# The mixer's scaled B and C tiles written batch by batch, and the sums of squares of a pair of heads taken in four column groups

### What does this kernel compute?

```python
value = silu(conv(...))                                  # [4, 1024, 512], 32 heads of 16 channels
bc = einsum('bti,oi->bto', value, W_bc).reshape(Bsz, T, H, 4, N)      # N = 32 states
bc = bc / (sqrt(sum(bc * bc, axis=-1, keepdims=True)) + EPS)
Bz, Bx, Cz, Cx = bc[..., 0, :], bc[..., 1, :], bc[..., 2, :], bc[..., 3, :]
def step(carry, inp):                                    # z, s: [batch, head, state, channel]
    z, s = carry
    S = 1 / (1 + dt * k + dt * dt * A)
    z = S * (z - dt * A * s + dt * (Bz * u))
    s = s + dt * z + dt * (Bx * u)
    y = einsum('bhn,bhnd->bhd', Cz, z) + einsum('bhn,bhnd->bhd', Cx, s)
    return (z, s), y
```

### Which lines change?

The last VectorE instructions of `inputs` and `read_out` write the rotated tiles by batch (for each batch, `i`, then time) where they wrote time outer and batch inner, so that TensorE reads contiguous columns; the first of these writes now waits for both products `m1` and `m2`, since its target overlaps what the second still reads. Neighbouring elements of a write now lie 128 elements apart, one batch after the other. The tile of squares has two buffers, and the sum of squares is taken once for two pieces: four matmuls on the four column groups, two times a step where it was four times two; in a step, the first comes after the third projection, the second after the first batch of `mixed_states`.

```diff
--- before.py
+++ after.py
@@ -370,7 +370,7 @@
         sg = sb("sg", [P, 4, UT])
         xs = sb("xs", [P, 2, DM])
         bc = sb("bc", [P, GP, 4, 2, UT])
-        sq = sb("sq", [P, 2, UT])
+        sq = sb("sq", [P, 2, 2, UT])
         nr = sb("nr", [P, UT])
         pq = sb("pq", [P, 2, UT])
         fb = sb("fb", [P, 2, 2, UT])
@@ -437,6 +437,14 @@
         def turns(v):
 
             return v.rearrange("p (t b) -> p t b", b=B)
+
+        def flat(gp, c):
+
+            return bc[:, gp, c].rearrange("p i t -> p (i t)")
+
+        def late(v):
+
+            return v.rearrange("p (b i t) -> p i t b", b=B, i=2)
 
         xv = x.rearrange("(q r u s) m -> u r s q m", q=2, r=2, s=L)
         x1v = x1.rearrange("(q r u s) m -> u r s q m", q=2, r=2, s=L)
@@ -606,18 +614,18 @@
                                        start=(k == 0), stop=(k == 3))
                 mm.then_inc(ring_full, 1)
 
-            def summed(u, gp, i):
+            def summed(u, gp, half):
 
                 n = GP * u + gp
-                p = 4 * n + i
-                g, first = 2 * gp + i // 2, 2 * (i % 2)
-                pe.wait_ge(sq_ready, p + 1)
-                if i == 0 and n > 0:
+                g = 2 * gp + half
+                pe.wait_ge(sq_ready, 4 * n + 2 * half + 2)
+                if half == 0 and n > 0:
                     pe.wait_ge(nr_root, n)
-                for v in range(2):
-                    c = first + v
-                    mm = pe.matmul(ssp[H * c:H * c + H, 0:UT], sel[:, g, :], sq[:, v, :],
-                                   start=(i < 2), stop=(i >= 2))
+                for i in range(2):
+                    for v in range(2):
+                        c = 2 * i + v
+                        mm = pe.matmul(ssp[H * c:H * c + H, 0:UT], sel[:, g, :], sq[:, i, v, :],
+                                       start=(half == 0), stop=(half == 1))
                 mm.then_inc(sums_done, 1)
 
             def inputs_turned(u, gp):
@@ -628,7 +636,7 @@
                 for v in range(2):
                     for b in range(B):
                         mm = pe.transpose(kp[:, v, b * P:(b + 1) * P],
-                                          turns(bc[:, gp, v].rearrange("p i t -> p (i t)"))[:, :, b], ident[:])
+                                          flat(gp, v)[:, b * P:(b + 1) * P], ident[:])
                     mm.then_inc(bt_full, 1)
 
             def causal_products(u, gp):
@@ -641,8 +649,8 @@
                             for j in range(J):
                                 r = slice(N * j, N * j + N)
                                 mm = pe.matmul(kp[L * i:L * i + L, j, b * L:(b + 1) * L],
-                                               turns(bc[r, gp, v, i, :])[:, :, b],
-                                               turns(bc[r, gp, 2 + v, i, :])[:, :, b],
+                                               flat(gp, v)[r, b * P + i * L:b * P + (i + 1) * L],
+                                               flat(gp, 2 + v)[r, b * P + i * L:b * P + (i + 1) * L],
                                                start=(v == 0), stop=(v == 1), skip_group_check=True)
                 mm.then_inc(k_full, 1)
 
@@ -661,10 +669,10 @@
                             for j in range(J):
                                 r = slice(N * j, N * j + N)
                                 pe.matmul(yp[r, b * L:(b + 1) * L], hpad[r, v, i, b, :],
-                                          turns(bc[r, gp, 2 + v, i, :])[:, :, b],
+                                          flat(gp, 2 + v)[r, b * P + i * L:b * P + (i + 1) * L],
                                           start=(b == 0 and i == 0 and v == 0), stop=False, skip_group_check=True)
                     if b == 0 and more:
-                        summed(un, gn, 3)
+                        summed(un, gn, 1)
                 for v in range(2):
                     for b in range(B):
                         for j in range(J):
@@ -697,9 +705,11 @@
             for gp in range(GP - 1):
                 for i in range(4):
                     projected(0, gp, i)
-                    if gp > 0 or i > 0:
-                        summed(0, gp - (i == 0), (i - 1) % 4)
-            summed(0, GP - 2, 3)
+                    if i == 2:
+                        summed(0, gp, 0)
+                    elif i == 0 and gp > 0:
+                        summed(0, gp - 1, 1)
+            summed(0, GP - 2, 1)
             for u in range(NU):
                 for gp in range(GP):
                     un, gn = (u, GP - 1) if gp == 0 else (u + 1, gp - 1)
@@ -708,15 +718,13 @@
                     if more:
                         projected(un, gn, 0)
                         projected(un, gn, 1)
-                        summed(un, gn, 0)
                     if gp == 0 and u > 0:
                         outputs(u - 1)
                     causal_products(u, gp)
                     if more:
                         projected(un, gn, 2)
-                        summed(un, gn, 1)
+                        summed(un, gn, 0)
                         projected(un, gn, 3)
-                        summed(un, gn, 2)
                     mixed_states(u, gp, more, un, gn)
                     mixed_values(u, gp)
             outputs(NU - 1)
@@ -756,13 +764,13 @@
                 act.wait_ge(ring_full, p + 1)
                 o = ring[:, p % 2, :].rearrange("p (v t) -> p v t", v=2)
                 nc.scalar.copy(bc[:, gp, first:first + 2, i // 2, :], o).then_inc(bc_ready, 1)
-                if p > 0:
-                    act.wait_ge(sums_done, p)
-                nc.scalar.activation(sq[:], o, ACT.Square).then_inc(sq_ready, 1)
+                if p >= 2:
+                    act.wait_ge(sums_done, p // 2)
+                nc.scalar.activation(sq[:, p % 2], o, ACT.Square).then_inc(sq_ready, 1)
 
             def norms(u, gp):
                 n = GP * u + gp
-                act.wait_ge(sums_done, 4 * n + 4)
+                act.wait_ge(sums_done, 2 * n + 2)
                 if n > 0:
                     act.wait_ge(fac_out, 16 * n)
                 nc.scalar.activation(nr[:], ssp[:, 0:UT], ACT.Sqrt).then_inc(nr_root, 1)
@@ -966,9 +974,10 @@
                 other = [mark(V.tensor_tensor(split(m[:]), rows(0, 1, 2 * gp + i), twice(bc[:, gp, 1, i, :]), ALU.mult))
                          for i, m in enumerate((m1, m2))]
                 for i, m in enumerate((m1, m2)):
-                    need(other[i])
-                    V.tensor_tensor(bc[:, gp, 0, i, :], fb[:, i, 1, :], m[:, 1, :], ALU.subtract)
-                    ins = V.tensor_tensor(bc[:, gp, 1, i, :], m[:, 0, :], fb[:, i, 0, :], ALU.subtract)
+                    need(other[1])
+                    V.tensor_tensor(late(flat(gp, 0))[:, i], turns(fb[:, i, 1, :]), turns(m[:, 1, :]), ALU.subtract)
+                    ins = V.tensor_tensor(late(flat(gp, 1))[:, i], turns(m[:, 0, :]), turns(fb[:, i, 0, :]),
+                                          ALU.subtract)
                 ins.then_inc(in_ready, 1)
 
             def read_out(u, gp):
@@ -990,8 +999,10 @@
                 other = [mark(V.tensor_tensor(split(m[:]), rows(1, 1, 2 * gp + i), twice(bc[:, gp, 3, i, :]), ALU.mult))
                          for i, m in enumerate((m1, m2))]
                 for i, m in enumerate((m1, m2)):
-                    need(other[i])
-                    ins = V.tensor_tensor(bc[:, gp, 2:4, i, :], fc[:, i], m[:], ALU.add)
+                    need(other[1])
+                    ins = V.tensor_tensor(bc[:, gp, 2:4].rearrange("p c i t -> p c (i t)")
+                                          .rearrange("p c (b i t) -> p i c t b", b=B, i=2)[:, i],
+                                          split(fc[:, i]), split(m[:]), ALU.add)
                 ins.then_inc(out_ready, 1)
 
             def mask(u, gp):
```

### What does the profiler show before the change?

One profiled execution on the slowest core, in us unless ns is written; L12 is line 12 of the kernel. 1 busy time (PEld: TensorE's weight loads), 2 busy tenths in 40 slices (PEclk: granted clock), 3 DMA queues, 4 the chain that ended last, 5 costly groups with the idle time before them and its releaser, 6 DMA issues. The chain is left out here.

```text
span 3338.3 us, 84244 instructions
## 1 busy us (share of the span) xinstructions
PE 2954.9 (89%) x34360; PEld 2207.6 (66%) x34360; DVE 2063.4 (62%) x7109; ACT 1302.6 (39%) x2246; POOL 286.6 (9%) x227
## 2 busy tenths in 40 slices
PE   5885799999999999999999998698699389999996
PEld 2344577778777787778778876333275156888885
DVE  5445898889999999999899987455532000111110
ACT  3443355444554554455545452233221011333332
POOL 0000000000000000000000000000003700344333
PEclk9887899999999999999999998799869589999998
DMA  6556332543254424442454322200042211787777
GB/s 227 151 156 173 87 94 67 127 103 93 68 128 107 100 71 113 117 102 80 93 122 107 94 68 69 72 1 1 29 203 70 97 37 35 189 207 204 201 202 215
DMA packets 333204, 373.98 MB, mean 112 GB/s; under 512 B 62254, under 2 KB 294848, under 8 KB 328128
## 3 DMA queue, kind: packets, MB, share of 16 engines
q1 hardware_dynamic: 310400, 340.20, 36.5%
q0 software_dynamic: 22464, 28.95, 4.3%
HBM read 269.17 MB, written 104.04 MB: 112 GB/s over the span
## 5 line engine op out<-in xcount | busy, mean ns | idle before, releaser
L605 PE MATMUL ring<-valt,wbc 128*128 128x256 f32 x4096 | 945.0, 387 | 29.9 <-DMA valt<-valt_scratch 27.6
L605 PEld LDWEIGHTS ring<-valt,wbc 128*128 128x128 f32 x4096 | 773.8, 193 | 166.9 <-issue 60.8
L758 ACT COPY bc<-ring 128x512 f32<-128x512 f32 x256 | 149.3, 583 | 738.4 <-PE ring L605 738.4
L918 DVE TENSOR_TENSOR uu<-phi,coef 128x64 f32<-128x64 f32 x2048 | 362.6, 219 | 2.1
L924 DVE TENSOR_TENSOR phi<-phi,uu 128x64 f32<-128x64 f32 x2048 | 362.4, 219 | 0.0
L2023 DVE TENSOR_SCALAR f_yr<-fp_y,f_meta 128x256 f32<-128x256 f32 x124 | 54.3, 480 | 415.4 <-PE fp_y L1839 415.4
L663 PE MATMUL yp<-bc,hpad 32*32 32x64 f32 x8192 | 260.3, 289 | 2.5 <-DVE hc L1024 2.5
L663 PEld LDWEIGHTS yp<-bc,hpad 32*32 32x32 f32 x8192 | 225.3, 121 | 53.3 <-issue 53.1
L1901 ACT ACTIVATE f_hT<-fp_h,f_b 128x256 f32<-128x256 f32 x248 | 117.4, 473 | 328.8 <-PE fp_h L1830 328.8
L1839 PE MATMUL fp_y<-f_w,f_hT 128*128 128x256 f32 x992 | 230.7, 386 | 7.9
L1712 POOL DMA_INDIRECT acc_scratch<-f_yr,f_meta x124 | 192.5, 1553 | 448.4 <-DVE f_yr L2023 290.9
(11 more groups left out here) (226 smaller groups left out, 4144.8 us busy)
## 6 DMA issues: line engine op xcount, KB each, us to landing
f_w<-in_W_dram SPq DMA_DIRECT2D x128, 512.0 KB
coef<-par_scratch SPq DMA_DIRECT2D x128, 256.0 KB, 5.7
fb<-fac_scratch SPq DMA_DIRECT2D x512, 64.0 KB, 2.2
fc<-fac_scratch SPq DMA_DIRECT2D x512, 64.0 KB, 2.6
xg_scratch<-f_fill SPq DMA_DIRECT2D x16, 1032.0 KB, 17.1
f_xr<-xg_scratch SPq DMA_DIRECT2D x64, 258.0 KB
vtok_scratch<-p_vtok SPq DMA_DIRECT2D x32, 512.0 KB, 7.0
dub<-vtok_scratch SPq DMA_DIRECT2D x16, 1024.0 KB, 5.4
```

What stands on the lines that cost most here:

```text
L605: mm = pe.matmul(ring[:, p % 2, v * UT:(v + 1) * UT], wbc[:, k, g, first + v, :], valt[:, u % 2, k, :], start=(k == 0), stop=(k == 3))
L758: nc.scalar.copy(bc[:, gp, first:first + 2, i // 2, :], o).then_inc(bc_ready, 1)
L918: made[k] = mark(V.tensor_tensor(uu[:, k].rearrange("p i (g b) -> p i g b", b=B), phi[:, t, ::-1, k, :].rearrange("p i (g b) -> p i g b", ...
```

### How long did it take before?

| | before |
|---|---|
| time, median of 3 runs | 3361.45 us (3345.15 to 3367.01) |
| profiled execution: its time, its span | 3340.12 us, 3338.3 us |
| TensorE, VectorE, ScalarE busy, whole span | 2954.9 us (89%), 2063.4 us (62%), 1302.6 us (39%) |
| the 100 us from 1100: TensorE, VectorE, ScalarE busy | 97.30, 91.69, 49.01 us |
| the 800 us from 700: VectorE waiting for `fb` loads | 55.5 us in 15 waits |
| the same 800 us: VectorE waiting for TensorE | 0.2 us in 1 wait |
| the same 800 us: TensorE waiting for ScalarE's squares | 15.4 us in 7 waits |

### What was predicted before the run?

The prediction took VectorE's work and its waits for the `fb` loads to bound the mixer. It summed 3361 + 13 (new waits) - 3 (last steps) to about 3370 us, between 3335 and 3465.

### Faster or slower?

The edit cost 1.2% of the run time.

The kernel after takes 3407.83 us (median of 10 runs, 3380.63 to 3414.41), the kernel before 3364.01 us (10 runs, 3345.15 to 3378.6): a ratio of 1.0123 (95% interval 1.0095 to 1.0152), so 44 us slower by the medians. The profiled executions have spans of 3389.6 us after and 3338.3 before.

A forecast was written before the change was run, and what follows sets the result against it.

The forecast's parts named there:

- The case with the largest chance, within 1%: Whole kernel: time within 1% of the kernel before, chance 0.56.
- slower by over 1%: Whole kernel: more than 1% slower than before, chance 0.30.
- VectorE and not TensorE sets the pace: Mixer: VectorE's 92% of work and its `fb` waits fill the stretch; it waits for TensorE 0.2 us in 800.
- TensorE's gain: Mixer: fewer drains and contiguous columns save TensorE 2 to 3 us of a 25 us step, which becomes idle time.
- some 3 us, behind VectorE's last rotation: Last steps after VectorE's last rotation: the only place where the faster TensorE shortens the kernel, some 3 us.
- the first write must now wait for the second product: VectorE's first write waits for the second product: about 0.1 us, twice a step, 128 times, some 13 us.
- the scattered writes keep the old 0.42 us for 256 elements: VectorE's scattered writes were taken at the old duration, 0.42 us for 256 elements, adding nothing.
- the danger: VectorE's scattered writes at the strided scan's pace, 676 ns where these take 420: 131 us, about 3500 us in all.
- nothing in the change reaches VectorE's waits for the factor loads: VectorE's `fb` waits, about 8 us a unit, stay; halving them would give 64 us, but nothing seen reaches them.
- the longer wait of a unit: VectorE's longer `fb` wait starts with its own product, passes through the store and eight loads; faster TensorE does not shorten it.

### Why was the prediction right in its range, and which term was too small?

The main cause of the 44 us: VectorE sets the pace of the mixer, and the change makes four products of 256 elements and two of 512 in each of 64 steps write their elements 512 bytes apart, at 607 and 1066 ns where they took 419 and 685. With the new waits and TensorE's new reading kept, and only the places of the writes put back, the kernel took 3357.3 us where the changed one takes 3407.8: these writes alone are worth 50 us by the medians and 44 in the profiled executions. With VectorE's part of the change made alone the kernel took 3410.2 us, the time of the whole change.

The forecast of 3370 us lay 38 us under the measured time. It foresaw 9 us of the 44, and the time is inside the range only because the range reached 95 us above the forecast, not because the sum was good. The case with the largest chance, within 1%, did not come; slower by over 1%, at 0.30, did.

- That VectorE and not TensorE sets the pace, though TensorE was 97% busy: right. It rested on two numbers, VectorE waiting 55.5 us in 800 for its factor loads and 0.2 us for TensorE. TensorE's gain has the size that was foreseen, 2 to 3 us a step: its busy time in 800 us, about 30 steps, fell from 775 to 694 us when it kept all of its gain and VectorE paid nothing. That kernel took 3346.5 us, 13 us less than the 3359.4 of before (11 by the ratio). The prediction had only some 3 us, behind VectorE's last rotation. They do not show there: from the start of the last rotation to the end of the execution it is 1275 us before, 1278 with TensorE's gain alone and 1277 with the whole change. What shows in the profiled executions is 7 us ahead of it, 6 of them in the waits for the factor loads (126.4 to 120.4 us); the rest of the 13 is not explained.
- That the first write must now wait for the second product, 0.1 us twice a step, 13 us in all: right. Adding only that wait took the kernel from 3346.5 to 3357.3 us, 10.8.
- That the scattered writes keep the old 0.42 us for 256 elements: wrong, and this is the term that was mis-sized, at zero. They take 0.607 us, and by the starts each holds VectorE 0.11 us longer; the wide ones hold it 0.30 us longer each. That is 4 x 0.11 + 2 x 0.30, about 1.04 us a step without the new waits, 67 us in 64 steps, of which 44 to 50 reach the end. The prediction had seen the danger and priced it by a scan that steps through its tile, 676 ns for 256 elements, at 131 us. That is twice too much: it took the whole difference of the durations, 0.26 us, where the writes last 0.19 us longer and delay the next instruction by 0.11. Whether the scan takes 676 ns for its steps or for being a scan was not tested. The price lay between the two, and the forecast took one end of it.
- That nothing in the change reaches VectorE's waits for the factor loads: wrong by 23 us. It holds for the longer wait of a unit, the one before its fourth step, which the prediction had followed through the store (94.7 us in all before, 97.1 after). The shorter one, before the third step, has the longer work ahead of it and is covered: 31.6 us became 6.7, and all the waits 103.8 where they were 126.4. With VectorE's part alone they fell to 103.4 us in the same way, so TensorE had no hand in it.
- In the profiled executions the sum closes: VectorE's own work grew by 83 us from the first scaling to the last rotation, its waits for the factor loads fell by 23 and its other waits by 8.5, together 51.5; the span grew by 51.3. TensorE's gain has no term in this sum: with VectorE's part alone the same stretch is only 3 us longer than with the whole change. The medians differ by 44 and not 51; the ten runs of the kernel before alone lie 33 us apart.

### What carries over to other kernels?

Ask of each engine what it waits for, not how busy it is: an engine at 97% for which the one that sets the pace does not wait gave back 7 to 13 us here, and work moved from it to the engine that sets the pace was paid for, less the waits that it covers (67 us of longer writes, 44 to 50 at the end). A change of layout moves a stride from the reader to the writer; price it on the engine that bears it, with the measured cost of a stride on that engine, and look which of its waits the longer work will cover. Where no row shows that cost, put the forecast between the old duration and the dearest row, and count by the distance of the starts and not by the durations.

### What did the runs show of the hardware?

- VectorE's fp32 products pay for an operand that steps from place to place: 256 elements took 419 ns contiguous, 607 ns with elements written 512 bytes apart, and 616 ns with contiguous writes and both operands read 16 bytes apart. The Trainium skill, SBUF — State Buffer, in the cachelines row of its Specifications (TRN2), says that each access which crosses to a new 16-byte line pays a penalty. The trace agrees in direction, for the write and for the reads; the amount, 45% and 47% more than the contiguous duration here, only the runs give. The kernel's reads of `phi` go four contiguous elements at a time and cost nothing more: 685 ns for 512, as the contiguous products of the kernel before (L985 and L994).
- TensorE pays too: the 64-column products with the carried state took 289 ns each with columns 16 bytes apart and 216 ns with contiguous ones, and their busy time in 800 us went from 118.8 to 61.6 us, for 4% fewer of them. With VectorE's part alone, where TensorE still reads 16 bytes apart, it stayed at 289 ns.
- Part of TensorE's gain goes into its clock: while it was 97% busy the mean granted clock of 700 to 1500 us was 0.99 of the upper level (2.4 GHz), and with the new waits between its matmuls it is 0.93; the projections, whose operands are untouched, went from 384 to 395 ns. No run shows that it costs time here: VectorE's part alone, at a clock of 0.98, takes 3410.2 us and the whole change, at 0.93, 3407.8.
- Four matmuls on four column groups took as long as two had: 0.64 us for eight records where four took 0.63.

```profile
1120.25 0.64 PE L627 MATMUL ssp<-sq,sel 128*32 128x256 f32 x8 [0.60 <-ACT sq L769]
```
```profile
1106.58 0.63 PE L619 MATMUL ssp<-sq,sel 128*32 128x256 f32 x4
```
